# Moving one norm, one selection and the last images' ends in a two-layer attention kernel

## What was changed

The first norm of image 2 goes from step 11 of image 0 to step 22 (the others stay at 11), and on GpSimd the squares of image 1 go ahead of the normalisation of image 2. In `USUAL`, `sel` goes from 25 to 26. Eight small matmuls are added on TensorE before image 0. At the end, the rest of image 6 and the whole of image 7 no longer follow one another: image 7's steps 0 to 3 (its token product and first statistics and norm) are put before image 6's step 34 (its output products), on TensorE, ScalarE and VectorE; the turns of the two PSUM banks follow the new order. The fillers of `WARM` are unchanged.

```diff
-AT_LN0 = 11
+AT_LN0, AT_LN0_FIRST = 11, 22
...
-USUAL = After(tok=3, ..., rt=22, rb=23, sel=25, s2=27, ...
+USUAL = After(tok=3, ..., rt=22, rb=23, sel=26, s2=27, ...
...
+def tail():
+    last = [(IMAGES - 1, s) for s in range(AFTER_END)]
+    before = [(IMAGES - 2, s) for s in range(STEPS, AFTER_END)]
+    k, m = ENDING.wout - STEPS, ENDING.tok + 1
+    return before[:k] + last[:m] + before[k:] + last[m:]
...
 # b_turns
-    for g in range(STEPS * (IMAGES + 3)):
-        for n in range(IMAGES):
-            for s, k0, count in b_uses(plan(n)):
-                if s == g - STEPS * (n + (2 if n == IMAGES - 1 else 1)):
+    steps = [(n, g - STEPS * (n + 1)) for g in range(STEPS, STEPS * IMAGES) for n in range(IMAGES - 1)]
+    for n, step in steps + tail():
+        for s, k0, count in b_uses(plan(n)):
+            if s == step:
...
 # GpSimd, image
+                if n == 0:
+                    square(1)
                 if n + 2 < IMAGES:
                     normalise(n + 2)
-                if n + 1 < IMAGES:
+                if 0 < n < IMAGES - 1:
                     square(n + 1)
...
 # TensorE, ahead of image 0
+            for _ in range(8):
+                pe.matmul(FIRST[7][:, 0:P], ident[:, :], ident[:, :], start=True, stop=True)
...
 # TensorE, ScalarE and VectorE, the end (TensorE also with the fillers of image 7's steps)
-            for s in range(STEPS, AFTER_END):
-                after_tasks(IMAGES - 2, s)
-            for s in range(AFTER_END):
-                after_tasks(IMAGES - 1, s)
+            for n, s in tail():
+                after_tasks(n, s)
...
 # VectorE, image
-                    if s == AT_LN0 and n + 2 < IMAGES:
+                    if s == (AT_LN0_FIRST if n == 0 else AT_LN0) and n + 2 < IMAGES:
                         first_norm(n + 2)
```

More of the change, by code:

```diff
@@ L58 @@
 After = namedtuple("After", "tok norm1 t q1 pk sc rt rb sel s2 exp2 e2 pt tok2 norm2 tt2 t2 ff gelu wout out")
-USUAL = After(tok=3, norm1=8, t=12, q1=13, pk=15, sc=(18, 19, 20, 21), rt=22, rb=23, sel=25, s2=27, exp2=28, e2=28, pt=30,
+USUAL = After(tok=3, norm1=8, t=12, q1=13, pk=15, sc=(18, 19, 20, 21), rt=22, rb=23, sel=26, s2=27, exp2=28, e2=28, pt=30,
               tok2=31, norm2=34, tt2=33, t2=37, ff=(39, 39), gelu=39, wout=40, out=(41, 43))
@@ L112, in b_turns @@
     turns, used = {}, [0, 0]
-    for g in range(STEPS * (IMAGES + 3)):
-        for n in range(IMAGES):
-            for s, k0, count in b_uses(plan(n)):
-                if s == g - STEPS * (n + (2 if n == IMAGES - 1 else 1)):
-                    for k in range(k0, k0 + count):
-                        turns[n, k] = used[k % 2]
-                        used[k % 2] += 1
+    steps = [(n, g - STEPS * (n + 1)) for g in range(STEPS, STEPS * IMAGES) for n in range(IMAGES - 1)]
+    for n, step in steps + tail():
+        for s, k0, count in b_uses(plan(n)):
+            if s == step:
+                for k in range(k0, k0 + count):
+                    turns[n, k] = used[k % 2]
+                    used[k % 2] += 1
     return turns
@@ L816, in _ @@
                 image(n)
-            for s in range(STEPS, AFTER_END):
-                after_tasks(IMAGES - 2, s)
-            for s in range(AFTER_END):
-                for _ in range(WARM.get(s, 0)):
+            for n, s in tail():
+                for _ in range(WARM.get(s, 0) if n == IMAGES - 1 else 0):
                     for a in range(2):
```

## The computation

```python
# layer 0, per image: 8 heads of 16
xn  = norm(x) * ln_scale + ln_bias
q, k, v = split(xn @ w_qkv + b_qkv)
x   = x + softmax(q k^T / 4) v @ w_out + b_out          # 1024 x 1024 per head

# layer 1, per image
tok = x @ Win + b_in
t   = norm(tok) * g1 + be1
q, k, v = t @ Wq, t @ Wk, t @ Wv
pk, pv  = mean of k, v over 4x4 fields                    # 64 positions
red = max over heads and tokens of q pk^T                 # one number per position
sel = the 16 positions with the largest red
tok = tok + softmax(q pk[sel]^T / 4) pv[sel]
tok = tok + gelu(norm(tok) * g2 + be2 @ Wf1 + bf1) @ Wf2 + bf2
out = tok @ Wout + bout
```

## Baseline

| what | value |
|---|---|
| time, median of 3 runs | 869.61 us (867.92 to 872.97) |
| profiled execution, its own time | 874.13 us |
| its span | 872.4 us |
| TensorE (PE) busy | 803.8 us, 92% |
| ScalarE (ACT) busy | 604.4 us, 69% |
| VectorE (DVE) busy | 518.5 us, 59% |
| GpSimd (POOL) busy | 163.8 us, 19% |
| granted TensorE clock, mean | 0.956 |
| granted TensorE clock, 20 to 40 us | 0.74 |

### One profiled run, no edit

One profiled execution on the slowest core, in us unless ns is written; L12 is line 12 of the kernel. 1 busy time (PEld: TensorE's weight loads), 2 busy tenths in 40 slices (PEclk: granted clock), 3 DMA queues, 4 the chain that ended last, 5 costly groups with the idle time before them and its releaser, 6 DMA issues.

```text
span 872.4 us, 14477 instructions
## 1 busy us (share of the span) xinstructions
PE 803.8 (92%) x5139; PEld 382.3 (44%) x5139; DVE 518.5 (59%) x1518; ACT 604.4 (69%) x683; POOL 163.8 (19%) x198
## 2 busy tenths in 40 slices
PE   7885987999999999999999999999999989899988
PEld 6221332335443445335543545345434445246665
DVE  6304344477757675678567675678357762466564
ACT  4594776767887788767886688768886876673112
POOL 2702103410322112410341030320311011000100
PEclk9797998999999999999999999999999999899979
DMA  3541333322514332522433241532242241301300
GB/s 75 99 79 41 61 62 67 80 43 44 98 36 96 59 55 56 119 46 41 89 81 59 44 81 40 112 62 44 43 107 46 45 69 26 82 7 31 74 1 25
DMA packets 45309, 52.91 MB, mean 61 GB/s; under 512 B 15920, under 2 KB 33968, under 8 KB 45232
## 3 DMA queue, kind: packets, MB, share of 16 engines
q1 hardware_dynamic: 45232, 51.92, 30.7%
HBM read 5.45 MB, written 4.19 MB: 11 GB/s over the span
## 4 chain that ended last, share of the span: by engine, by line
PE 60%; ACT 13%; DVE 9%; issue 5%; ACTq 0%; DVEq 0%
PE O L621 21%; PE S L606 14%; ACT Pr L840 9%; PE BC L635 5%; PE BC L627 3%; PE BC L732 3%; PE BC L718 2%; PE A L559 2%; PE BC L672 2%; PE S L824 2%; PE BC L654 2%; DVE rsel L1151 1%; DVE rgt L1150 1%; ACT hT L880 1%; ACT L840 1%
## 5 line engine op out<-in xcount | busy, mean ns | idle before, releaser
L840 ACT ACTIVATE Pr<-S 128x1024 f32<-128x1024 f32 x512 | 491.7, 1029 | 157.1 <-PE S L606 153.8
L621 PE MATMUL O<-Pr,Va 128*32 128x512 f32 x2048 | 272.8, 642 | 9.8 <-DVE OT L1059 9.1
L606 PE MATMUL S<-Qs,Ks 49*128 49x512 f32 x1024 | 218.4, 474 | 28.9 <-ACT Pr L840 25.4
L606 PEld LDWEIGHTS S<-Qs,Ks 49*128 49x128 f32 x1024 | 88.5, 188 | 181.3 <-ACT Pr L840 129.6
L621 PEld LDWEIGHTS O<-Pr,Va 128*32 128x32 f32 x2048 | 52.1, 112 | 122.4 <-issue 112.0
L488 POOL TENSOR_TENSOR q1l<-q1T,q1h 128x1024 fp32r<-128x1024 f32 x8 | 19.1, 2386 | 228.1 <-DVE q1h L1109 228.1
L1133 DVE TENSOR_REDUCE r<-BC 128x1 f32<-128x512 f32 x64 | 41.2, 685 | 30.7 <-PE BC L672 30.7
L451 POOL TENSOR_SCALAR xn<-X,ln 128x128 f32<-128x128 f32 x56 | 46.0, 833 | 33.3 <-DVE ln L972 33.3
L1059 DVE STREAM_TRANSPOSE OT<-O 128x512 f32<-128x512 f32 x32 | 22.8, 714 | 42.0 <-PE O L621 41.8
L855 ACT ACTIVATE tT<-BC,cols 128x512 f32<-128x512 f32 x32 | 23.4, 777 | 31.1 <-PE BC L627 31.1
L502 POOL TENSOR_TENSOR tokx<-tokx_new,tok_bias 128x1024 f32<-128x1024 f32 x8 | 18.9, 2365 | 120.9 <-DVE tokx_new L978 120.9
(11 more groups left out here) (187 smaller groups left out, 988.4 us busy)
## 6 DMA issues: line engine op xcount, KB each, us to landing
Qs<-qh SPq DMA_DIRECT2D x128, 64.0 KB, 2.3
Ks<-kh SPq DMA_DIRECT2D x128, 64.0 KB, 2.3
Q1s<-q1h SPq DMA_DIRECT2D x64, 128.0 KB, 2.4
X<-in_x_dram SPq DMA_DIRECT2D x8, 512.0 KB, 4.1
Qs<-ql SPq DMA_DIRECT2D x64, 64.0 KB, 2.4
Ks<-kl SPq DMA_DIRECT2D x64, 64.0 KB, 2.3
attnT<-On SPq DMA_DIRECT2D x128, 32.0 KB, 2.0
Q1s<-q1l SPq DMA_DIRECT2D x32, 128.0 KB, 2.4
```

Of the source, the lines that this page charges most:

```text
L606: mm = pe.matmul(S[:, c, a * HALF:(a + 1) * HALF], Ks[head, j, kb * P:(kb + 1) * P], Qs[head, j, c * HALF:(c + 1) * HALF], start=True, sto ...
L621: mm = pe.matmul(O[r:r + 32, :], Va[:, kb, 2 * j + a, :], Pr[:, (STEPS * n + s) % 3, c, a * HALF:(a + 1) * HALF], start=(kb == 0), stop=(k ...
L840: act.activation(Pr[:, g % 3, c, :], S[:, c, :], ACT.Exp, scale=SCALE).then_inc(probs_ready, 1)
```

## Forecast, written ahead of the run

TensorE, busy for 92% of the span, was taken to bound the kernel through its standstills and low granted clock; 10 + 6.5 + 2 + 0.5 = 19 us gave 850.5 us, range 842 to 859.

## Measured

The kernel now needs 1.7% less time.

The changed kernel takes 855.97 us (median of 20 runs, 851.19 to 866.2); the kernel before, in 20 runs beside them, takes 870.49 us. The ratio is 0.9834 with a 95% interval of 0.9812 to 0.9856: 14.4 us faster (870.49 x 0.0166). The profiled execution of the changed kernel took 855.3 us with a span of 853.6 us; the one of before has a span of 872.4 us and its time, 874.13 us, lies 3.6 us above that median, so the two traces differ by more (18.8 us of span) than the medians do.

The account below looks back on a forecast made before the run.

Parts of the forecast that it names:

- 10 us for image 0: Image 0, 65 to 80 us: with image 2's first norm at step 22, nearly all of TensorE's lost 10 us should return.
- 6.5 for the selections: Step 25, six images: O's products could start near 287.2 instead of 287.83, 0.6 us an image, plus clock; 6.5 us taken.
- 2 for the start: Before the first scores: eight small matmuls fill part of a gap, clock 0.74 from 20 to 40 us; 2 of possible 4 us.
- 0.5 for the end: End: last token product some 5 us earlier, but TensorE's order has no gaps and still holds 56 fillers; 0.5 us.
- The other part of that term: Products behind the selection: up to 2 us more an image if the clock then stays up, within the 6.5 us.

## Review

### Why the prediction was right, and where its sum was not

The prediction forecast 850.5 us (842 to 859) as a sum of 10 us for image 0, 6.5 for the selections, 2 for the start and 0.5 for the end. The kernel takes 855.97 us, 14.4 us less than before (ratio 0.9834, 0.9812 to 0.9856).

**The main cause is the wait for image 2's X, its input, in image 0.** In the kernel before VectorE stood 20.3 us at the first norm of image 2, and the division of O that TensorE needed for step 16 stood behind it in program order; TensorE waited 8.9 us and came back at a clock of 0.58. The rows of the kernel before, from the issue of X's load on:

```profile
65.91 0.39 SPq L284 DMA_DIRECT2D X<-in_x_dram  x1
70.31 1.64 DVE L948 BATCH_NORM_STATS2 st<-X 128x6 f32<-128x128 f32 x8 [20.30 <-DMA X<-in_x_dram]
75.08 0.72 DVE L1059 STREAM_TRANSPOSE OT<-O 128x512 f32<-128x512 f32 x1
75.94 1.93 PE L621 MATMUL O<-Pr,Va 128*32 128x512 f32 x8 [8.93 <-DVE OT L1059]
```

The same steps with only the norm moved:

```profile
67.49 0.72 DVE L1061 STREAM_TRANSPOSE OT<-O 128x512 f32<-128x512 f32 x1 [16.33 <-PE O L623]
68.35 1.07 PE L623 MATMUL O<-Pr,Va 128*32 128x512 f32 x8 [0.17 <-DVE OT L1061]
...
81.99 1.63 DVE L950 BATCH_NORM_STATS2 st<-X 128x6 f32<-128x128 f32 x8
```

Moving that norm from step 11 to step 22, with the squares ahead of the normalisation, took 859.53 us by itself against 870.57 (ratio 0.9886, 0.9819 to 0.9953): about 11 us. In the traces, the time between VectorE's first and second transposes of O in image 0 falls from 27.28 us to 18.54, the next two intervals by 0.7 and 0.2: 9.7 us. This step of the prediction was right in mechanism and in size; the traces show no wait that the norm at step 22 brings.

**The selection was mis-sized: 6.5 us forecast, none measured.** Alone it gave 869.94 us against 870.57 (ratio 1.0000, 0.9962 to 1.0038), and with it put back to 25 the rest of the change still took 857.33 us (ratio 0.9822, 0.9788 to 0.9857). The change lets TensorE use `hot`, the result of VectorE's ranking, one step later (`sel` at 26 instead of 25). The prediction saw rightly that the wait for hot (1.65 us) would become a wait for O's transpose (1.15), because VectorE ranks first and transposes after. It failed in pricing that as 0.6 us an image. In the kernel before, the two selection matmuls and a step's scores stand between hot and O's products (286.57 to 287.83 us in one image), half of it beside O's transpose, which ends at 287.14, in time that TensorE had to wait anyway. A step later the products do start sooner behind the start of that transpose (0.85 us instead of 1.39), but the selection matmuls then run behind the products (277.02 to 278.13 us in the same image of the changed kernel), in time that counts. From one transpose of O to the one eight steps later it is 21.3 to 21.5 us with the low clock and 19.7 to 19.8 without, at step 25 as at 26.

The other part of that term, up to 2 us an image "if the clock then stays up", is real as a price (1.6 us) but not something the move secures. An idle stretch of 1.65 us was followed by the 1.2 GHz level (the 16 products in 2.9 to 3.6 us instead of 1.92 at the 2.4 GHz level; the granted clock over them was 0.55 in one image of the kernel before and 1.00 in the same image of the changed kernel) in 20 of the 24 selections of four kernels with `sel` at 25, and one of 1.15 us in 10 of the 18 of three kernels with it at 26. With the wait filled by matmuls it was so in none of six, which shows that the idleness brings it. Whether 10 of 18 is truly rarer than 20 of 24 stays open; the times put a bound on it, 0.4% at most, and over all runs the clock does not rise: its median is 0.9605 in ten runs with the selection alone moved and 0.961 in 19 of the kernel before. The Trainium skill, "TensorE: Matmul & The Clock Gate", Part 1, says that activity releases the throttle and that the moment varies from run to run of one kernel. The runs agree with the second: the mean granted clock of the changed kernel lies anywhere from 0.958 to 0.976 in its 20 runs.

What makes hot late was in the trace all along and the change does not touch it. VectorE ranks beside GpSimd's squares (kernel before, one image and then image 7):

```profile
281.84 1.95 POOL L480 TENSOR_TENSOR squares<-qh 128x1024 bf16<-128x1024 f32 x1 [16.26 <-DVE kl L986]
282.06 0.21 DVE L1149 TENSOR_REDUCE rcol<-rsel 64x1 f32<-64x64 f32 x1
282.31 1.52 DVE L1150 TENSOR_SCALAR rgt<-rB,rcol 64x64 f32<-64x64 f32 x1
283.74 1.89 POOL L480 TENSOR_TENSOR squares<-kh 128x1024 bf16<-128x1024 f32 x1
283.75 1.96 DVE L1151 SCALAR_TENSOR_TENSOR rsel<-rB,rcol,below 64x64 f32<-64x64 f32 x1
...
833.74 0.21 DVE L1149 TENSOR_REDUCE rcol<-rsel 64x1 f32<-64x64 f32 x1
833.98 0.25 DVE L1150 TENSOR_SCALAR rgt<-rB,rcol 64x64 f32<-64x64 f32 x1
834.15 0.27 DVE L1151 SCALAR_TENSOR_TENSOR rsel<-rB,rcol,below 64x64 f32<-64x64 f32 x1
```

The same two instructions (L1150 and L1151) take 1.52 and 1.96 us while the squares run, and 0.25 and 0.27 in image 7, where GpSimd is idle; each slow one ends within 0.1 us of a squares instruction. That is 2.96 us of delay to hot. Not every VectorE instruction is held: the reduction ahead of them takes 0.21 us either way. The Trainium skill, "SBUF — State Buffer", section "SBUF: two separate sides", describes a port pair that VectorE and GpSimd share as an exclusive lock, where the second fully blocks; on VectorE's side it names instructions in a two-port mode and those with two inputs from SBUF. The rows agree with it for L1151, which has two such inputs (rB and below), and for the reduction, which has one; whether L1150 ran in a two-port mode no row shows. Moving the squares was not tried.

**The start: 2 us forecast, none measured by itself.** The prediction took it that eight small matmuls ahead of image 0 would lift a clock of 0.74. Added alone to the kernel before, they took 871.03 us against 870.59 (ratio 1.0000, 0.9973 to 1.0028). They do not reliably keep the clock up: of four profiled kernels that have them, two had it at full speed from 28 to 38 us, and two had 0.83 and 0.66 there, with stretches at 0.71 and 0.57 (the four kernels without them had 0.50 to 0.66). With the norm left at step 11, TensorE also waits afterwards for the division behind X's norm. Whether that wait takes back what a better start gains is not shown: with the eight matmuls alone TensorE's wait there was 11.4 us instead of 8.9, but because X's load was issued 2.8 us later, not because TensorE came sooner.

**The end: 0.5 us forecast, 0.0 in the trace.** The prediction said that TensorE's own order there has no gaps, so that the same work in another order ends at the same time, and so it is: 82.1 us from the last transpose of the attention to the end of the span, before and after. VectorE is ready 3.4 us before the 56 filler matmuls end. With 24 fillers instead of 56 the end became 4.2 us shorter in the trace. The median of that kernel's four runs (856.26 us) does not show it, because their clock was lower; at the same mean granted clock, 0.966, its spans are 852.5 and 854.6 us against 856.4 and 857.1 with 56.

**What stays open, and where luck came in.** The norm alone gave 11 us, and no other part showed a gain by itself: 3.5 us of the 14.4 are not attributed. They go with the granted clock. Its median is 0.9695 in the 20 runs of the changed kernel and 0.965 in the four with the norm alone, and at like clocks the two kernels are alike (at 0.966 and 0.968, spans of 856.6 and 857.0 us with the norm alone, 854.9 to 858.1 in six runs of the changed kernel). Whether the rest of the change brings the higher clock or the four runs fell low by chance is not shown; the interval of the norm alone (0.9819 to 0.9953) holds the whole change's ratio. The forecast put 9 us on the three smaller parts. Without these 3.5 us the kernel would stand at about 859.5 us, just outside the range: that the time fell inside it is in part luck.

### What to carry to other kernels

Look for an engine that stands at a load in program order with other engines' work behind it, and move the task that needs the load: 20 us of VectorE's waiting cost TensorE 10. (Issuing the load earlier was not tried; in the kernel before it is issued at 65.91 us and used at 70.31.) When a wait moves a step later, list what used to run while it lasted; that work is then paid for elsewhere, and the sum may be zero although the wait got shorter. Fillers that keep a clock up belong to the order they were tuned for: an end that becomes shorter on another engine stays as long as the fillers.

### What was not expected of the hardware

- One selection, one program, two values: 21.4 or 19.75 us from transpose to transpose, changing from image to image, with an idle stretch of 1.15 to 1.65 us ahead of it. Six such steps of 1.6 us can move a run by up to 10 us. The 20 runs of the changed kernel lie between 851.19 and 866.2 us, and the slower ones have the lower clock: 0.976 in the fastest, 0.958 in the slowest.
- A 64x64 VectorE instruction of 0.25 us takes 1.52 us beside a GpSimd instruction of 1.95 us, and ends with it, while a reduction beside the same GpSimd instruction keeps its 0.21 us.
